# Softmax layer of a graph network: the products' sum scan moves behind the next score product

### What is the reference?

```python
w_m = (efeat @ W_msg + b_msg).reshape(E, in_f, -1)
w_a = (efeat @ W_attn + b_attn).reshape(E, in_f, -1)
h_src = feat[src][:, :, None]
e1 = w_m * h_src
e2 = w_a * h_src
seg_max = jax.ops.segment_max(e2, dst, num_segments=N)
ex = jnp.exp(e2 - seg_max[dst])
denom = jax.ops.segment_sum(ex, dst, num_segments=N)
attn = ex / denom[dst]
ft = jax.ops.segment_sum(e1 * attn, dst, num_segments=N)
return ft.sum(axis=1)
```

### Which lines change?

The products' sum leaves its place behind the weights' sum. It is issued one chunk later, between the score product and the maximum scans; the last two chunks get theirs at the end of the layer. The signal that both sums are made goes with it.

```diff
+            def sums(c, q, n):
+
+                if n == 1:
+                    dve.wait_ge(a_be, c + 1)
+                op = v.tensor_tensor_scan(sums_out[q][:, 2 * n:2 * n + 2, :].rearrange("p h c -> p (h c)"), aa[q].rearrange("p h c -> p (h c)"),
+                                          sums_in[q][:, 2 * n:2 * n + 2, :].rearrange("p h c -> p (h c)"), 0.0, ALU.mult, ALU.add)
+                if n == 1:
+                    op.then_inc(a_q, 1)
+
             def front(c, b, r):
...
                 v.tensor_tensor(e2, e2, x_cols, ALU.mult)\
                  .then_inc(a_e2, 1)
+                if started(c, 2):
+                    sums(c - 2, b % 2, 1)
                 dve.wait_ge(a_neg[q], turn(b, r) * 16 + 16)
...
-            def sums(c, b, r):
-                q = b % 2
+            def weights_sum(c, b, r):
                 dve.wait_ge(a_ab, c + 1)
                 if started(c, 1):
                     dve.wait_ge(a_kept, c)
                 if started(c, 2):
                     dve.wait_ge(a_t, (c - 1) * TPC)
-                decay = aa[q].rearrange("p h c -> p (h c)")
-                for n in range(2):
-                    if n == 1:
-                        dve.wait_ge(a_be, c + 1)
-                    last = v.tensor_tensor_scan(...)
-                last.then_inc(a_q, 1)
-
-            pipeline(dve, [(front, 0), (side, 0), (sums, 1)])
+                sums(c, b % 2, 0)
+
+            def last_products_sum(c, b, r):
+                if isinstance(c, int) and c >= C - 2:
+                    sums(c, b % 2, 1)
+
+            pipeline(dve, [(front, 0), (side, 0), (last_products_sum, 2), (weights_sum, 1)])
```

More of the change, by code:

```diff
@@ L1116, in sums @@
                     dve.wait_ge(a_t, (c - 1) * TPC)
-                decay = aa[q].rearrange("p h c -> p (h c)")
-                for n in range(2):
-                    if n == 1:
-                        dve.wait_ge(a_be, c + 1)
-                    last = v.tensor_tensor_scan(sums_out[q][:, 2 * n:2 * n + 2, :].rearrange("p h c -> p (h c)"), decay,
-                                                sums_in[q][:, 2 * n:2 * n + 2, :].rearrange("p h c -> p (h c)"), 0.0, ALU.mult, ALU.add)
-                last.then_inc(a_q, 1)
-            pipeline(dve, [(front, 0), (side, 0), (sums, 1)])
+                sums(c, b % 2, 0)
[3 more added lines that the diff above has]
+            pipeline(dve, [(front, 0), (side, 0), (last_products_sum, 2), (weights_sum, 1)])
             done = linker(node_chain, 0)
```

### Where does the old version spend its time?

How to read it: one execution, slowest core, us unless ns; L and a number is a source line. 1 busy time by engine, 2 the same in 40 slices (tenths; PEclk the granted TensorE clock), 3 DMA queues, 4 the chain that set the end, 5 groups by cost and what they waited for, 6 DMA issues and landing times. The chain is left out here.

```text
span 6669.6 us, 149783 instructions
## 1 busy us (share of the span) xinstructions
PE 5497.2 (82%) x42095; PEld 4016.5 (60%) x42095; DVE 5941.2 (89%) x6933; ACT 3096.4 (46%) x5301; POOL 4881.3 (73%) x4609
## 2 busy tenths in 40 slices
PE   6676767677765799996999799979996987968885
PEld 3343433343433577775888588858885987945553
DVE  8999999999999777776999699969997987959996
ACT  5666666666665433333444344434442000025553
POOL 7888777777776677776777677767776776757775
PEclk8989898988897899998999899989998998979998
DMA  5444444444444333333444344434443332322221
GB/s 168 162 161 160 159 158 162 158 162 158 158 158 146 102 105 105 104 105 78 118 116 117 82 117 117 118 82 117 117 118 72 79 71 61 78 39 54 53 53 34
DMA packets 821080, 747.22 MB, mean 112 GB/s; under 512 B 307526, under 2 KB 568513, under 8 KB 820732
## 3 DMA queue, kind: packets, MB, share of 16 engines
q1 hardware_dynamic: 447868, 346.14, 19.6%
q10 hardware_dynamic: 237552, 311.17, 13.2%
q0 software_dynamic: 135568, 88.78, 8.4%
HBM read 427.70 MB, written 317.85 MB: 112 GB/s over the span
## 5 line engine op out<-in xcount | busy, mean ns | idle before, releaser
L617 POOL DMA_INDIRECT xg<-node_table,idx x3166 | 2994.8, 946 | 1154.3 <-issue 881.9
L955 PE MATMUL psum<-kw_sb,arena 128*128 128x256 f32 x6464 | 1734.5, 381 | 0.3 <-DVE arena L1310 0.3
L890 PE MATMUL psum<-arena 128*128 128x144 bf16 x22410 | 1529.3, 227 | 191.4 <-ACT arena L748 124.9
L890 PEld LDWEIGHTS psum<-arena 128*128 128x128 bf16 x22410 | 1447.0, 98 | 299.8 <-issue 242.4
L1319 DVE TENSOR_REDUCE arena<-arena 128x64 f32<-128x1024 f32 x1010 | 1221.6, 1210 | 167.0 <-PE psum L911 166.7
L552 POOL DMA_INDIRECT xg<-in_x_rep,idx x808 | 1142.7, 1414 | 249.9 <-issue 223.1
L1310 DVE TENSOR_TENSOR arena<-psum,xg 128x1024 f32<-128x1024 f32 x1010 | 1222.0, 1210 | 96.3 <-PE psum L957 77.7
L955 PEld LDWEIGHTS psum<-kw_sb,arena 128*128 128x128 f32 x6464 | 1041.8, 191 | 344.2 <-issue 97.8
L826 PE MATMUL psum<-arena,wa_sb 128*128 128x512 f32 x808 | 572.1, 847 | 490.4 <-DVE arena L1097 485.4
L757 ACT COPY arena<-psum 128x128 f32<-128x128 f32 x707 | 185.9, 263 | 1597.1 <-PE psum L932 1577.5
L1121 DVE TENSOR_TENSOR_SCAN arena<-arena 128x1026 f32<-128x1026 f32 x404 | 905.5, 2283 | 0.3 <-issue 0.3
(11 more groups left out here) (216 smaller groups left out, 6105.9 us busy)
## 6 DMA issues: line engine op xcount, KB each, us to landing
softmax_sums<-arena ACTq DMA_DIRECT2D x202, 1024.0 KB, 5.9
arena<-edge_hidden SPq DMA_DIRECT2D x606, 256.0 KB
arena<-start_mask SPq DMA_DIRECT2D x202, 256.0 KB, 3.7
edge_hidden<-arena ACTq DMA_DIRECT2D x202, 256.0 KB
xg<-node_table,idx POOLq DMA_INDIRECT x3166
running_sums<-arena ACTq DMA_DIRECT2D x707, 64.0 KB
arena<-src_key SPq DMA_DIRECT2D x404, 96.0 KB
arena<-ef_parts SPq DMA_DIRECT2D x1212, 21.0 KB
```

The costliest lines, as they stand in the source:

```text
L617: pool.indirect_dma_start(xg3[:, b, k * F:(k + 1) * F], None, tables[p], bass.IndirectOffsetOnAxis(ap=idx3[:, b, k:k + 1], axis=0)).then_i ...
L890: last = te.matmul(ps_g(p, b, k), hot[b][:, (j * m + k) * P:(j * m + k + 1) * P], xs[part][:, j * GF:(j + 1) * GF], start=(j == 0 and part ...
L955: last = te.matmul(o, hb[q][:, k * P:(k + 1) * P], kw3_sb[:, :], start=True, stop=p == 1)
```

### How fast was the old version?

| | |
|---|---|
| median of 3 runs | 6670.39 us (6665.58 to 6670.67) |
| profiled execution | 6671.39 us, span 6669.6 us |
| VectorE (DVE) busy | 5941.2 us, 89% |
| TensorE (PE) busy | 5497.2 us, 82% |
| GpSimd (POOL) busy | 4881.3 us, 73% |
| ScalarE (ACT) busy | 3096.4 us, 46% |
| sum scans, L1121, 404 | 905.5 us, 2283 ns each |
| maximum scans, L1084, 404 | 496.4 us, 1271 ns each |
| attention matmuls, L826, 808 | 572.1 us, 847 ns each; idle before them 490.4 us |
| row transposes, L850, 3232 | 448.0 us, 282 ns each |

### What happened to the run time?

New time over old: 1.0344, so slower.

The kernel became slower: 6898.67 us (6895.08 to 6908.86, 5 runs) against 6670.67 us (6665.58 to 6675.59, 5 runs), a ratio of 1.0344 with a 95% interval of 1.0329 to 1.0358. That is 228 us more, where 32 us less was forecast. Over some 200 chunks it is 1.1 us a chunk.

A forecast was written before the change was run, and what follows sets the result against it. VectorE was taken to bound the softmax layer; 6670 - 40 (pause and overlaps) + 8 (chunks at the lower clock) = 6638 us, 8 times in 10 between 6618 and 6785.

The forecast's parts named there:

- VectorE bounds the softmax layer: Softmax layer: VectorE works with hardly a pause, about 10.3 us a chunk, some 200 times over.
- the pause and the overlaps behind the score product: VectorE, score product to first maximum scan: an independent scan between lets all overlap, about 0.2 us less a chunk, 40 in all.
- A chunk was to take 10.15 us: At full clock: 2.0 attention matmuls, 0.15 signals, 8.0 score product to difference, the same as VectorE's own sum.
- What decides is the clock: TensorE's attention matmuls: 10.15 us a chunk at full clock, 11.5 at the lower; full expected for most, 8 us given back.
- two of 1.6: TensorE: row transposes mid-wait split its long idle stretch into two of some 1.6 us, nearer the 1.06 that kept the clock.
- The strongest way to slower: Clock still falls before about half the attention blocks: 100 chunks at 1.4 us more, less 40, 6770 us; slower 0.31.

### Why was the prediction wrong?

The prediction forecast 6638 us, and the kernel took 6898.67. The main cause is GpSimd, which the prediction left out. A sum scan on VectorE, both of whose inputs lie in SBUF, and GpSimd's work get in each other's way, in two ways that the trace after the change shows. A GpSimd instruction that starts within such a scan ends only behind it: gathers 0.74 to 0.81 us behind, after 2.3 to 3.0 us for 0.94. And a scan that starts while GpSimd's product of weights and messages runs ends 2.15 to 2.17 us behind the product, after 3.1 to 4.4 us for 2.28. (A gather that already runs does not hold a scan by itself, and is not held: see the end.)

The stretch from 300 to 1900 us shows what the change does with that, by chunk (the stretch divided by the number of products; a gather's hold is its mean length less the 0.945 us of one that is not held). The last column is the kernel after the change with the products' sum made to read one input from PSUM:

| | before | after | one input of the products' sum in PSUM |
|---|---|---|---|
| chunk, us | 1600 / 155 = 10.3 | 1600 / 139 = 11.5 | 1600 / 153 = 10.5 |
| gathers held, us | 4 x (1.408 - 0.945) = 1.9 | 4 x (1.641 - 0.945) = 2.8 | 4 x (1.173 - 0.945) = 0.9 |
| GpSimd waits for the exponentials, us | 113.2 / 155 = 0.7 | under 0.1 | 284.0 / 153 = 1.9 |
| GpSimd busy, us | 1279.04 / 155 = 8.3 | 1425.08 / 139 = 10.3 | 1111.60 / 153 = 7.3 |
| mean sum scan with both inputs in SBUF, us | 2.28 | 2.96 | 2.30 |

Before, the two sums lay back to back, and GpSimd was held for 1.9 us a chunk with 0.7 us to spare. Cut into two scans with other work between them, they meet more of its instructions: 217 held gathers for 155 pairs before, 278 held instructions for 278 scans after, so 1.4 and 2.0 a chunk. Gathers lose 0.9 us a chunk more; the small casts and subtractions of every fourth chunk, of which two groups took 1.9 us on average for 0.3 to 0.4, another 0.9; and a rarer index gather (L591, 2.8 us for 0.98) another 0.2. Together that is the 2.0 us by which GpSimd's busy time a chunk grew, and the 0.7 us do not cover it. GpSimd then sets the pace, its product slides back until it meets the weights' sum, and VectorE waits inside the scan: the weights' sum takes 3.64 us on average, 1.36 us a chunk more than the 2.28 that the products' sum keeps.

Point by point:

- "VectorE bounds the softmax layer" was read from its few pauses. That held before, where VectorE waited for no other engine in the stretch, and no longer after: VectorE is 99.5% busy (1592.64 of 1600 us) while it waits, since the wait is recorded inside the scans.
- About 40 us were to come from the pause and the overlaps behind the score product. The pause did go, 26.1 us to 0.2. With one of the four gathers a chunk left out, so that GpSimd has time, the kernel took 6652.80 us, 19 us less than before: the pause was read rightly, but the term was sized at twice what it brought there.
- A chunk was to take 10.15 us, with 2.2 us for each of the two sum scans, the length read from their old place. This is the step that failed: the weights' sum took 3.64 us on average and the chunk 11.5 us. The first chunks after the change still show the forecast pace: score products start at 94.98 and 105.14 us, 10.2 us apart, then the next ones at 116.12 and 128.31, as the weights' sum grows to 3.12 and 4.35 us.
- "What decides is the clock" failed too. For the attention matmuls the clock came out as expected or better: 696 ns on average over the stretch, 846 before, and a score product that waited for them for 7.4 us in 1600. TensorE's idle stretch did split in two, but into 0.7 us ahead of the attention matmuls and 3.0 us ahead of the row transposes on average, and not into two of 1.6. The granted clock did fall to 0.50 (1.2 GHz) still, as behind an idle stretch of 4.55 us that ended at 1014.16 us, but during the row transposes, where it did not hold up VectorE.
- The strongest way to slower, 6770 us by slow attention matmuls, named the wrong engine, and the range up to 6785 us rested on it. A loss by GpSimd was no term of it.

What shows the cause: with the products' sum reading one input from PSUM and all of GpSimd's work in place the kernel took 6693.03 us, with one gather of four left out 6652.80 us, with GpSimd's product cut to an eighth 6651.94 us, and in all three the weights' sum was back at about 2.3 us. Putting the product ahead of the gathers, with no work less, took 6898.23 us: the wait then showed partly as a semaphore wait (44.2 us in the stretch) and the pace was the same. The shares of gathers, casts and index gathers above are read from the trace; no run takes one of these holds away alone.

The Trainium skill, page "SBUF — State Buffer", section "SBUF: two separate sides", states that VectorE and GpSimd share a pair of SBUF ports as an exclusive lock, which a VectorE instruction with two SBUF inputs takes against a GpSimd instruction that reads SBUF, and that whichever starts first keeps it while the loser blocks fully. By that rule the scan with one input in PSUM should leave GpSimd alone and the one with two should not; the trace agrees, with gathers at 1.17 us on average where the products' sum read one input from PSUM and 1.64 us where both lay in SBUF. In one point it does not agree: in the kernel with one gather left out, 90 scans of the stretch started while a gather ran, and neither blocked the other (scans 2.28 to 2.32 us, gathers 0.94 to 1.01). There the measurement decides.

### What carries over to other kernels?

Before two VectorE instructions with both inputs in SBUF are moved apart, look at GpSimd's list beside them: its instructions that take two or three times their shortest length, and the idle time it has left per round. Here two such instructions back to back held 1.4 GpSimd instructions a chunk, and cut apart 2.0. And a VectorE that is 99% busy need not be doing work: compare the mean length of a group with its shortest.

### What did the runs show that was not expected?

- A scan can start first and still run second. One started at 1506.91 us, in the last 0.04 us of a gather (1506.01 to 1506.95); GpSimd's product, which started at 1506.97, still ran first, and the scan ended 2.17 us after the product (1511.33 and 1509.16), 4.42 us long. So it went with all 35 scans of the stretch that started within a gather with the product right behind it, though they started up to 0.59 us ahead of the product. Where the product was not the next instruction, a running gather did not hold a scan, as in the first of these two groups, both from the kernel after the change. Why the product comes first is not shown.

```profile
96.12 2.28 DVE L1071 TENSOR_TENSOR_SCAN arena<-arena 128x1026 f32<-128x1026 f32 x1
95.97 0.94 POOL L552 DMA_INDIRECT xg<-in_x_rep,idx  x1 [0.30 <-issue]
```

```profile
1005.77 4.93 DVE L1071 TENSOR_TENSOR_SCAN arena<-arena 128x1026 f32<-128x1026 f32 x1
1005.39 0.94 POOL L552 DMA_INDIRECT xg<-in_x_rep,idx  x1 [0.31 <-issue]
1006.35 2.19 POOL L563 TENSOR_TENSOR arena<-arena 128x1024 f32<-128x1024 f32 x1
```

- A maximum scan, with one input in PSUM, kept its length beside everything that GpSimd did: 1.25 to 1.28 us in the kernel after the change, 1.26 to 1.29 before.
- Even a tiny product on GpSimd is held: with an eighth of the elements it took 0.94 us on average, for 0.44 at the least, and ended some 0.23 us behind the products' sum, within which 155 of 157 started.
